# Self-attention's begin: the fourth group's stack after the first group's maxima, eight score pieces of the second group ahead

### What does this kernel compute?

```python
qkv = x @ in_proj_w.T + in_proj_b
scores = jnp.einsum('bqhd,bkhd->bhqk', q, k) * d ** (-0.5)
scores = jnp.where(_mask(s)[None, None], -jnp.inf, scores)   # keys behind the query
attn = jax.nn.softmax(scores, axis=-1)
ctx = jnp.einsum('bhqk,bkhd->bqhd', attn, v).reshape(b, s, e)
return ctx @ out_proj_w.T + out_proj_b
```

### What was edited?

Ahead of the fourth group's loads, the sync engine waits until the first group's three transfers of maxima have landed. The first eight pieces of the second group are taken out of the first group's steps: TensorE does three of them ahead of the transposition of the first group's maxima and five behind it, and VectorE reduces all eight after it has copied nmT. The other 30 are spread over the same eight steps.

```diff
--- before.py
+++ after.py
@@ -107,6 +107,7 @@
 
 NP, NS, GROUPS = len(PIECES), len(PV_STEPS), B * NG
 RUN = 8
+AHEAD = 8
 
 
 def pieces_at(G, k):
@@ -116,7 +117,8 @@
         at, spread = k, RUN
     if g >= GROUPS:
         return []
-    return [(g, i) for i in range(at * NP // spread, (at + 1) * NP // spread)]
+    first = AHEAD if g == 1 else 0
+    return [(g, i) for i in range(first + at * (NP - first) // spread, first + (at + 1) * (NP - first) // spread)]
 
 
 def job_at(G, k):
@@ -346,6 +348,7 @@
                 store_parts(0, 2)
                 store_parts(0, 3)
                 load_stack(0, 2)
+                sp.wait_ge(nm_loaded, 48)
                 load_stack(0, 3)
                 for b in range(B):
                     if b > 0:
@@ -614,6 +617,8 @@
                     maxima(0, i)
                 split_maxima(0)
                 keep_maxima(0)
+                for i in range(AHEAD):
+                    maxima(1, i)
                 for G in range(GROUPS):
                     b, g = G // NG, G % NG
                     for k in range(NS):
@@ -773,8 +778,12 @@
                     begin(job)
                 for i in range(NP):
                     piece(0, i)
+                for i in range(3):
+                    piece(1, i)
                 all_kept_before(len(FIRST_JOBS) - 1)
                 turn_maxima(0)
+                for i in range(3, AHEAD):
+                    piece(1, i)
                 all_kept_before(len(FIRST_JOBS))
                 pe.wait_ge(ones_set, 3)
                 for G in range(GROUPS):
```

### Where does the old version spend its time?

The page is one execution under the profiler, slowest core; times in us unless marked ns, Lnnn a source line. Parts: engine busy times, 40 slices in busy tenths (PEclk is TensorE's granted clock), DMA queues, the critical chain, the costliest instruction groups (busy, mean ns, idle before and its releaser), DMA issues. The chain is left out here.

```text
span 2268.3 us, 28803 instructions
## 1 busy us (share of the span) xinstructions
PE 1858.0 (82%) x8960; PEld 1080.6 (48%) x8960; DVE 1618.1 (71%) x4025; ACT 1062.9 (47%) x2736; POOL 640.7 (28%) x958
## 2 busy tenths in 40 slices
PE   6699999999985589999989989796886400399997
PEld 3244444544433356676644434574453200276775
DVE  4677767768832368888754888664886699689996
ACT  1366666667661255655623877341112500145443
POOL 5023133141110011221100540242333102367765
PEclk8799999999997899999989999898997755699999
DMA  8416144054002510000000000004000300100000
GB/s 198 65 37 106 30 78 85 9 99 71 2 1 80 179 43 1 1 1 1 1 1 0 0 0 0 1 0 104 1 0 6 69 0 0 35 13 15 17 15 19
DMA packets 57016, 78.53 MB, mean 35 GB/s; under 512 B 21294, under 2 KB 46245, under 8 KB 53157
## 3 DMA queue, kind: packets, MB, share of 16 engines
q1 hardware_dynamic: 54553, 76.36, 15.6%
q10 hardware_dynamic: 2316, 0.40, 0.1%
HBM read 49.28 MB, written 27.06 MB: 34 GB/s over the span
## 5 line engine op out<-in xcount | busy, mean ns | idle before, releaser
L540 DVE TENSOR_REDUCE nm<-banks 128x1 f32<-128x512 f32 (+3 forms) x608 | 368.7, 655 | 143.8 <-PE banks L734 118.4
L480 ACT ACTIVATE PT<-banks 128x512 f32<-128x512 f32 (+3 forms) x768 | 345.2, 493 | 205.1 <-PE banks L747 191.8
L747 PE MATMUL banks<-Qs,Ks 99*128 99x512 bf16 (+3 forms) x768 | 249.5, 331 | 23.7 <-DMA Qs<-nmT 13.3
L1724 PE MATMUL banks<-XT,wguT 128*128 128x512 f32 x576 | 253.8, 604 | 8.5 <-ACT room L1716 5.0
L730 PE MATMUL banks<-Ks,Qs 96*128 96x512 bf16 (+3 forms) x768 | 235.8, 338 | 19.9 <-DVE nm L540 10.9
L1177 ACT ACTIVATE Pr<-banks,nmx 128x77 f32<-128x77 f32 x512 | 158.7, 328 | 86.9 <-DVE nmx L1049 86.6
L412 POOL TENSOR_SCALAR_AFFINE_SELECT PT<-PT 128x512 f32<-128x512 f32 x128 | 81.2, 635 | 390.8 <-ACT PT L480 390.8
L1724 PEld LDWEIGHTS banks<-XT,wguT 128*128 128x128 f32 x576 | 111.4, 194 | 148.8 <-issue 133.5
L762 PE MATMUL banks<-PT,V 128*32 128x512 f32 (+3 forms) x1536 | 163.7, 498 | 0.1
L747 PEld LDWEIGHTS banks<-Qs,Ks 99*128 99x128 bf16 x768 | 73.6, 98 | 185.6 <-ACT PT L480 121.9
L2520 PE MATMUL banks<-wguT,h_xqT 128*128 128x352 f32 x512 | 159.1, 464 | 0.1
(11 more groups left out here) (349 smaller groups left out, 3770.1 us busy)
## 6 DMA issues: line engine op xcount, KB each, us to landing
parts_d<-part SPq DMA_DIRECT2D x96, 128.0 KB, 2.4
Qs<-parts_d SPq DMA_DIRECT2D x96, 128.0 KB, 5.3
Ks<-parts_d SPq DMA_DIRECT2D x16, 384.0 KB, 9.8
vw_d<-room SPq DMA_DIRECT2D x32, 154.0 KB
VW<-vw_d SPq DMA_DIRECT2D x4, 1152.0 KB
X<-in_x_dram SPq DMA_DIRECT2D x4, 1024.0 KB, 10.8
Ks<-parts_d SPq DMA_DIRECT2D x16, 256.0 KB, 6.3
out_dram<-vt_xo SPq DMA_DIRECT2D x32, 128.0 KB, 1.7
```

What stands on the lines that cost most here:

```text
L480: act.activation(PT[:, K % 3, h, 0:n], scores_at(G, k, h)[:, 0:n], ACT.Exp, scale=HD0 ** -0.5).then_inc(exp_done, 1)
L540: dve.tensor_reduce(out, a, AX.X, ALU.max, negate=True).then_inc(s_maxed, 1)
L747: mm = pe.matmul(o[:, 0:q1 - q0], Ks[0:ROWSM, G % NG, h, j * P:(j + 1) * P], Qs[0:ROWSM, G % NG, h, q0:q1], start=True, stop=True)
L1724: mm = pe.matmul(ps[:, m, :], env.wguT[:, c, k, m * P:(m + 1) * P], env.XT[:, c, BLK * b:BLK * b + BLK], start=c == 0, stop=c == CH - 1)
```

### What were the times without the change?

| | before |
|---|---|
| time, median of 3 | 2270.49 us |
| profiled execution: time, span | 2270.0 us, 2268.3 us |
| TensorE matmul busy | 1858.0 us (82%) |
| VectorE busy | 1618.1 us (71%) |
| ScalarE busy | 1062.9 us (47%) |
| line 540, VectorE maxima of pieces, 608 in all | 368.7 us, mean 655 ns |
| line 747, TensorE scores for the exponential, 768 in all | 249.5 us, mean 331 ns; idle before them 23.7 us, of it 13.3 us until the transfer from nmT |
| line 480, ScalarE exponentials, 768 in all | 345.2 us, mean 493 ns |

### What happened to the run time?

Run time went down by 0.85%.

The kernel with the change took 2251.32 us (median of 6 runs, 2246.88 to 2254.68) beside 2270.6 us before (6 runs, 2265.48 to 2275.22): ratio 0.9915, 95% interval 0.9896 to 0.9933, that is 19 us less. In the profiled execution the span fell from 2268.3 to 2248.7 us.

The account below looks back on a forecast made before the run. The prediction took a transfer as the bound, with TensorE idle 13.33 us until the maxima are in Qs. Earlier scores (9 us) plus fewer pieces in the steps (4 us) made 13 us less: 2257.5 us, range 2250 to 2265.

Parts of the forecast that it names:

- The maxima wait out the fourth stack.: Before the first scores: the maxima's transfer waits nearly the whole fourth stack, 10.3 us; scores start near 73, not 82.22: 9 us.
- the end of the third stack: Ahead of the first scores: the third stack should be through near 71.5 us and the maxima near 72.5.
- The five pieces behind the transposition delay the scores to about 73.: Before the first scores: five pieces need VectorE's reductions from 69.2, 3.3 us, so TensorE is done with them near 73.
- Eight pieces fewer in the first group's steps are worth 4 us,: First group's first eight steps: VectorE is fully busy, eight reductions are 5.2 us; with TensorE close behind, 4 us counted.
- The strongest case for a slower time: First eight steps, some 28 us: TensorE's clock stays low, about 20 us of work at half rate more, giving 2277 us.
- The later load of the fourth stack holds nothing up.: Fourth stack, loaded from 73 to about 84, is first read late in the second group, after 113; no delay expected.
- All that follows shifts.: Everything after the first group's steps comes earlier by the full 9 + 4 = 13 us.

### Why was the prediction right, and where it was too small?

The forecast was 13 us less, 2257.5 us with a range from 2250 to 2265: 9 us from an earlier start of the first group's scores, 4 us from the pieces taken out of its steps. 19 us less was measured (2251.32 us, ratio 0.9915), inside the range but near its edge. **The main cause** is the one it rested on: three transfers of 8 KB, the first group's maxima, were held up behind the load of the fourth group's stack (1.57 MB of q and k rows). They took up to 12.4 us from issue to landing, and TensorE stood idle 13.33 us. With that load put behind them and nothing else changed they landed in 2.5 us at most, the first scores started at 72.03 and not at 82.22 us, and the kernel took 11 us less (0.9947 of the time before, 0.9931 to 0.9964). The eight score pieces moved ahead, alone, gave 5 us (0.9974, 0.9962 to 0.9985). The two parts add up to 0.79% of the time, the whole change gave 0.85% with an interval from 0.67 to 1.04%. Both terms of the forecast were too small, and together they measured 15.65 us in the first two traces; what the medians differ by beyond that was not forecast, and the last point below says what is known of it.

- *The maxima wait out the fourth stack.* Right, and shown by dose: with twelve, six and no blocks of 128 KB of that stack queued ahead, the longest landing was 12.4, 8.2 and 2.5 us. The gain was put at 9 us and measured 10.1 (82.22 to 72.10). One mis-sized step is the end of the third stack, expected near 71.5 us: in the changed kernel the DMA engines are busy only 0.27 of the time from 68 to 72 us, and the stacks' queue moved under 0.01 MB from 69 to 72, so that stack was through about when the maxima were issued, at 68.82, and there was nothing left to wait out.
- *The five pieces behind the transposition delay the scores to about 73.* This is the other mis-sized step. They ended with the transfer: the last piece started at 71.57 us, the scores at 72.10, while without any pieces ahead the scores started at 72.03. So the eight pieces cost nothing at the front.
- *Eight pieces fewer in the first group's steps are worth 4 us,* most of the 5.2 us of their reductions on VectorE. This was too low. The stretch from the first scores to the second group's maxima fell from 31.2 to 25.7 us, 5.5 us. With the pieces alone it was 26.6 us, 4.6 less; with only the fourth stack put behind the maxima 31.2, no less at all. So the term belongs to the pieces. TensorE was as short of time there as VectorE: its busy time fell by 4.3 us (29.62 to 25.34) and its idle time from 1.6 to 0.4 us, VectorE's busy time fell by 3.4 us (26.60 to 23.18). The last 0.9 us, which only both parts together bring, go with TensorE's granted clock, 0.95 in the stretch beside 0.91 with the pieces alone, where 10.50 us of idleness stood ahead of it; this is a reading, no run isolates it.
- *The strongest case for a slower time: the broken work ahead leaves TensorE's clock low through the first eight steps.* It did not come: in the changed kernel the granted clock is 0.66 from 72 to 76 us and 1.00 from 76 to 100.
- *The later load of the fourth stack holds nothing up.* Right, as far as the second group's maxima: it ran from 71.98 to about 83 us beside the steps, and with only that load put behind the maxima the steps were as long as before (31.2 us) and every engine as busy in them.
- *All that follows shifts.* To the issue of the last group's maxima, at 640.7 us before, the gain was 15.3 us, of the 15.65 reached at the second group's maxima (113.44 to 97.79). The other 4 us by which the first two traces' spans differ (2268.3 and 2248.7, 19.6 us) lie between the last maxima and the end of the cross-attention's kv projections, where the kernel before ran at the low clock for longer (these 64 matmuls took 19.0 us, in the changed kernel 16.8). A second execution of the kernel before ran them in 16.8 us and came from the last maxima to the next product in 89.4 us, like the changed kernel in 89.1, and not in 93.4. So that part of the first pair's difference is luck and not the change's. That second execution was late in its turn, by 1.9 us already at the issue of the first maxima. Counted from there, the two executions of the kernel before took 571.5 and 573.2 us to the last group's maxima, the two of the changed kernel 556.6 and 556.5: by these times the change is worth some 15 to 17 us. In a later set of runs one execution of the changed kernel (2250.73 us) was 16.1 us faster than the median of 15 executions of the kernel before (2266.82). How much of the 19 us between the medians is more than that can't be told, as the interval goes from 15 to 24 us.

### What carries over to other kernels?

A small transfer on the critical path can wait for the bulk that was issued ahead of it, as here, even if another engine's queue issues it; look for the one landing that is far above the median of its tile, see what was issued shortly before, and hold back the bulk that isn't needed soon. Then fill what is left of the wait with work taken out of the next stretch that both engines are busy in. Price the two apart: here the wait's end shifted everything by its full 10 us, and the pieces brought some 5 us by shortening steps in which TensorE was busy for 29.6 and VectorE for 26.6 of 31.2 us.

### What did the runs show of the hardware?

The maxima are issued by ScalarE's queue (10 in the page), the stacks by the sync engine's (1). In the kernel before, the DMA view of two windows, 75 to 78 and 78 to 80 us (packets, MB, time as a share of 16 engines), has:

```profile
DMA packets 97, 0.45 MB, mean 150 GB/s; under 512 B 42, under 2 KB 42, under 8 KB 42
...
q1 hardware_dynamic: 97, 0.45, 100.4%
...
DMA packets 71, 0.32 MB, mean 159 GB/s; under 512 B 33, under 2 KB 33, under 8 KB 33
...
q1 hardware_dynamic: 44, 0.31, 96.6%
q10 hardware_dynamic: 27, 0.01, 4.1%
```

In the windows from 69 to 72 and from 72 to 75 us queue 1 is the only one, and from 80 to 83 us queue 10 has the rest of its packets:

```profile
q1 hardware_dynamic: 96, 0.39, 103.0%
...
q1 hardware_dynamic: 99, 0.42, 103.3%
...
q10 hardware_dynamic: 117, 0.02, 8.3%
```

The first of the three transfers had been issued at 69.19 us, and no packet of queue 10 moved up to 78 us, while queue 1 filled the engines; 27 packets came from 78 to 80 and 117 from 80 to 83, as queue 1 ran dry. So here the second queue was not served in turn with the first, but after nearly all that stood ahead of it. The Trainium skill, "DMA: Bandwidth & Descriptors", section "Queues, rings and completion order", says that each DMA engine takes the queues that it has work for in turn, a packet at a time. If the maxima's packets were with the engines from 69 us on, they would have landed early by that, and this trace differs. What holds them back (the making of the descriptors, or the engines) no run here shows.

TensorE's restart after the load of the cross-attention's weights, in two executions of the kernel before, cost 2.2 us more in one than in the other (64 kv projections in 19.0 and 16.8 us, 463 and 424 ns each). In both TensorE had stood idle for 25 us and started again at 709.06 and 710.76 us; the granted clock from 715 to 720 us was 0.61 in the one and 0.97 in the other. The Trainium skill, "TensorE: Matmul & The Clock Gate", section "Part 1: The HAM clock gate", calls the number of slow matmuls after a start run-variable; the two traces agree.
